# A third head of each attention step gets its mask from GpSimd instead of TensorE, from step 6 on

## What was changed

From step 6 on, GpSimd adds the mask to the bias tiles of heads 0, 1 and 2, instead of 0 and 1. TensorE's mask matmul for head 2 falls away in these ten steps; the one for head 3 stays. In these steps VectorE's first instruction waits until the products of head 2 are done as well, and each head waits for its own add of GpSimd.

```diff
-MASKS_FROM, POOL_HEADS = 2, (0, 1)
+MASKS_FROM, MASKS_MORE_FROM = 2, 6
...
         def on_pool(s, head):
-            return s >= MASKS_FROM and head in POOL_HEADS
+            return head < pool_heads(s)
+
+        def pool_heads(s):
+            return 0 if s < MASKS_FROM else 2 if s < MASKS_MORE_FROM else 3
 
         def pool_units(s, head):
 
-            return len(POOL_HEADS) * (s - MASKS_FROM) + POOL_HEADS.index(head) + 1
+            return sum(pool_heads(k) for k in range(s)) + head + 1
...
                 for s in range(MASKS_FROM, STEPS):
-                    for head in POOL_HEADS:
+                    for head in range(pool_heads(s)):
                         masked(s, head)
...
                 def bias_and_max(s, head):
-                    dve.wait_ge(scores_ready, GH * s + max(head, 1) + 1)
+                    dve.wait_ge(scores_ready, GH * s + max(head, pool_heads(s) - 1, 1) + 1)
                     if on_pool(s, head):
                         dve.wait_ge(bias_masked, pool_units(s, head))
```

## What the kernel has to compute

```python
x = _ln(src) * (1.0 + scale) + shift                   # S = D = 512
q = (x @ Wq + bq).reshape(B, S, N_HEAD, HEAD_DIM).transpose(0, 2, 1, 3)    # 16 heads of 32
k = (x @ Wk + bk).reshape(B, S, N_HEAD, HEAD_DIM).transpose(0, 2, 1, 3)
v = (x @ Wv + bv).reshape(B, S, N_HEAD, HEAD_DIM).transpose(0, 2, 1, 3)
scores = jnp.einsum('bhqd,bhkd->bhqk', q / math.sqrt(HEAD_DIM), k)
scores = scores + attention_bias
scores = jnp.where(src_mask, -jnp.inf, scores.astype(jnp.float32))
probs = jax.nn.softmax(scores, axis=-1).astype(v.dtype)
ctx = jnp.einsum('bhqk,bhkd->bhqd', probs, v)
```

## The kernel as it stood

| what | value |
|---|---|
| time, median of 3 runs | 296.68 us (296.62 to 296.98) |
| the profiled execution: its own time, its span | 296.23 us, 294.5 us (slowest core) |
| spans of the eight cores | 289.3 to 294.5 us |
| TensorE, matmuls | 270.6 us busy, 92% of the span |
| VectorE | 207.9 us, 71% |
| ScalarE | 156.0 us, 53% |
| GpSimd | 100.5 us, 34% |
| GpSimd's mask adds (L398) | 28, 32.5 us busy |
| TensorE's mask matmuls (L878) | 36 |

### Its profile

One profiled execution on the slowest core, in us unless ns is written; L12 is line 12 of the kernel. 1 busy time (PEld: TensorE's weight loads), 2 busy tenths in 40 slices (PEclk: granted clock), 3 DMA queues, 4 the chain that ended last, 5 costly groups with the idle time before them and its releaser, 6 DMA issues. The chain is left out here.

```text
span 294.5 us, 5485 instructions; the slowest of 8 cores (289.3 to 294.5 us)
## 1 busy us (share of the span) xinstructions
PE 270.6 (92%) x2046; PEld 205.3 (70%) x2046; DVE 207.9 (71%) x475; ACT 156.0 (53%) x318; POOL 100.5 (34%) x109
## 2 busy tenths in 40 slices
PE   7978999989799999698889978999999998999893
PEld 7967877766577677364657677888888877787431
DVE  3774656476758757998889944798784699566693
ACT  2753757486657775676667635546564122313413
POOL 1280400899995443330331110000000006382760
PEclk9998799999799999999999999999999999999999
DMA  7999996394929529280300005964408100110103
GB/s 144 310 298 313 375 324 243 118 226 166 253 100 294 201 98 303 111 288 9 136 2 0 4 0 108 309 228 145 141 2 280 43 0 0 37 40 0 37 0 142
DMA packets 14185, 42.90 MB, mean 146 GB/s; under 512 B 1336, under 2 KB 1860, under 8 KB 11984
## 3 DMA queue, kind: packets, MB, share of 16 engines
q1 hardware_dynamic: 14160, 42.57, 45.1%
HBM read 41.49 MB, written 1.05 MB: 144 GB/s over the span
## 5 line engine op out<-in xcount | busy, mean ns | idle before, releaser
L697 ACT ACTIVATE at_probs<-at_probs,at_neg_max 128x512 f32<-128x512 f32 x64 | 46.0, 720 | 28.6 <-DVE at_neg_max L551 28.3
L1044 PE MATMUL shared<-h_hi,weights 128*128 128x512 f32 (+1 forms) x152 | 42.1, 361 | 3.6 <-DVE h_lo L623 2.3
L889 PE MATMUL at_ps_p<-padded,at_probs 128*128 128x128 f32 x256 | 35.7, 278 | 7.7 <-DVE at_probs_t L561 6.9
L889 PEld LDWEIGHTS at_ps_p<-padded,at_probs 128*128 128x128 f32 x256 | 30.5, 143 | 17.4 <-ACT at_probs L697 7.3
L1543 PE MATMUL ff_acc<-weights,ff_act_hi 128*128 128x512 f32 x128 | 42.1, 409 | 0.0
L398 POOL TENSOR_TENSOR at_probs<-at_probs,at_masked_add 128x512 f32<-128x512 f32 x28 | 32.5, 1187 | 26.4 <-DMA at_probs<-in_fside_Bx16xSxS 26.4
L551 DVE CUSTOM_DVE_ANT_0 at_probs<-shared,at_probs 128x512 f32<-128x512 f32 x48 | 31.5, 686 | 12.0 <-PE shared L872 5.2
L1044 PEld LDWEIGHTS shared<-h_hi,weights 128*128 128x128 f32 x152 | 27.1, 188 | 8.5 <-issue 3.9
L834 PE MATMUL at_ps_m<-weights 128*128 128x512 f32 x108 | 29.9, 419 | 1.4 <-ACT weights L754 1.4
L707 ACT COPY at_probs_t<-at_ps_p 128x512 f32<-128x512 f32 x47 | 26.2, 578 | 6.1 <-PE at_ps_p L889 6.1
L1193 POOL TENSOR_TENSOR rstd<-moments,eps 128x1 f32<-128x1 f32 x4 | 0.8, 190 | 81.1 <-DVE moments L1322 81.1
(11 more groups left out here) (243 smaller groups left out, 554.9 us busy)
## 6 DMA issues: line engine op xcount, KB each, us to landing
at_probs<-in_fside_Bx16xSxS SPq DMA_DIRECT2D x16, 1024.0 KB, 7.3
raw<-in_L_cond_W SPq DMA_DIRECT2D x4, 1024.0 KB, 7.7
at_w_ada<-in_L_cond_W_ada SPq DMA_DIRECT2D x4, 512.0 KB, 10.1
at_raw_b<-in_L_cond_W SPq DMA_DIRECT2D x2, 1024.0 KB, 8.7
ff_raw<-in_L_cond_W SPq DMA_DIRECT2D x2, 1024.0 KB, 6.6
at_probs<-in_x SPq DMA_DIRECT2D x2, 512.0 KB, 7.9
at_probs_t<-in_L_cond_Wv SPq DMA_DIRECT2D x1, 1024.0 KB, 17.5
at_wo<-in_L_cond_Wo SPq DMA_DIRECT2D x1, 1024.0 KB, 11.3
```

Source lines behind the costliest of these rows:

```text
L697: nc.scalar.activation(tile_of(s, head), tile_of(s, head), ACT.Exp, scale=-1.0, bias=neg_max[s % 2][:, head:head + 1], accum_out=sums[s % ...
L889: last = nc.tensor.transpose(ps_p[u % 2][:, t * P:(t + 1) * P], tile_of(s, head)[:, t * P:(t + 1) * P], ident[:, :])
L1044: last = nc.tensor.matmul(shared.banks[i % SCORE_BANKS][:, tokens], lhs, rhs, start=(k == 0 and tokens.start == 0), stop=(k == len(pairs) ...
```

## Forecast, written ahead of the run

TensorE was taken to bound steps 7, 8, 9, 11 and 15, VectorE steps 6, 10, 12, 13 and 14. Saving 1.1 us and giving back 1.7 us made +0.6, shaded to +0.4: 297.1 us, range 295.6 to 298.4.

## Timing with the edit

New time over old: 1.0052, so slower.

| | before | changed |
|---|---|---|
| time, median of 15 runs | 296.86 us | 298.47 us |
| time against before, 95% interval | 1 | 1.0052 (1.0029 to 1.0074) |
| the profiled execution: its own time, its span | 296.23 us, 294.5 us | 299.93 us, 298.1 us |
| spans of its eight cores, and their mean | 289.3 to 294.5 us, 292.5 us | 290.8 to 298.1 us, 293.5 us |
| VectorE's waits for GpSimd's mask adds, 84 to 160 us | none | none |

The forecast was 297.1 us with a range up to 298.4 us, so the time lies just above it, and the kernel is slower beyond the interval.

The account below looks back on a forecast made before the run.

Parts of the forecast that it names:

- The way in which it would become slower: About five meetings in steps 6, 10 and 12 each cost VectorE half an add: 2.9 us against 1.1 saved; chance 0.35.
- A mask matmul is worth 0.23 us where TensorE sets the pace: TensorE, steps 7, 8, 9, 11 and 15: matmuls start 0.23 us apart, so dropping one in each saves 1.1 us.
- pauses of 0.3 us at most: TensorE's weight loads in steps 7, 8, 9, 11 and 15: read as sign that TensorE sets the pace there.
- GpSimd's adds are in time: Ten added GpSimd adds of 1.16 us: step 6's end near 81 us, VectorE wants them from 88 us.
- the wait for head 2's products is nearly free: VectorE's start of a step: the four heads' third products run together, so waiting for head 2's costs almost nothing.
- Three meetings of half an add: VectorE's SBUF-only operations stand behind GpSimd adds in steps 6, 10 and 12: 0.6 us each, 1.7 us given back.
- Shading the sum from +0.6 to +0.4 us: Final adjustment of the whole sum, +0.6 to +0.4 us, because the meetings depend on when transfers land.

## Looking back

### Why the prediction was wrong

It forecast no clear change: 1.1 us saved on TensorE, 1.7 us given back by VectorE, 297.1 us. The kernel took 298.47 us, 0.52% more than before. The way in which it would become slower was named, with 298.5 us and a chance of 0.35; that this figure fits is luck, as its parts (1.1 us saved, 2.9 us lost in steps 6, 10 and 12) did not come.

**The main cause.** GpSimd's third adds for steps 13, 14 and 15 run while VectorE is in steps 10 to 12, and hold up its casts, subtracts and 128x4 operations there, so that TensorE waits longer for VectorE's copy. With the third head in steps 13 to 15 alone, the mean span of the cores rose by 1.0 us (293.57 against 292.57 us) and steps 10 to 12 took 23.3 us (22.5 before); with it in steps 6 to 12 alone, the time was 0.9996 of before and steps 10 to 12 took 21.8 us. With the ten adds made but all mask matmuls left on TensorE, the mean span rose by 1.26 us, so the adds make the loss, and not the fewer matmuls or VectorE's changed wait.

Point by point:

- **A mask matmul is worth 0.23 us where TensorE sets the pace; 1.1 us saved in steps 7, 8, 9, 11 and 15.** The size is right, the sum failed. Steps 8 and 9 fell from 7.38 and 7.40 us to 7.16 and 7.24 us. With the matmuls dropped and no adds in their place, the mean span fell by 0.86 us. In the change GpSimd's adds met VectorE in steps that TensorE bounds as well: step 7 fell to 6.12 us on four cores but rose to 6.89 us on the other four (6.33 before), and step 11 rose from 6.34 to 6.64 us on the mean. In step 15 TensorE did not set the pace to the end: before, it stood for 0.86 us ahead of the context products, where the prediction had read pauses of 0.3 us at most; with the change this became 1.08 us on every core, and from step 15 to the feed-forward both kernels take 18.6 us. The five steps together gained nothing (0.1 us longer).
- **GpSimd's adds are in time, and the wait for head 2's products is nearly free.** Right: VectorE waits for no add after step 5, and steps 13 and 14 are longer by 0.03 us in the kernels that have that wait, and one mask matmul less, there, where the clock is 1.00.
- **Three meetings of half an add, in steps 6, 10 and 12, 1.7 us in all.** This step failed, in places and size. These three steps lost 0.8 us (0.1, 0.2 and 0.45). In step 6 next to nothing was lost: VectorE's operations were already lengthened there, by 2.17 us before and 2.29 us after. The rest of the loss came where the list had none: in step 7 two 128x4 operations took 0.75 and 1.20 us and delayed the copy that TensorE waits for, and steps 10 to 12 together, with step 11, lost 0.95 us (22.51 to 23.47 us). VectorE's lengthening over steps 6 to 14 grew by 2.8 us, from 5.5 to 8.3; most of that, 1.8 us, lies in steps 7 and 8, where it cost little. Shading the sum from +0.6 to +0.4 us went the wrong way.
- **The clock.** Left out of the sum. After some of TensorE's stands (2.43 us in step 10 of core 5) the granted clock was 0.78 over the next step, which took 7.66 us instead of 6.3. In the traced execution this hit three of eight cores in steps 11 to 13, and steps 6 to 14 took 68.1 us on these and 66.3 us on the other five. Before, three cores had such a fall in step 5, and over all runs the mean granted clock is 0.979 with the change and 0.980 before. So a fall costs its core about 1.3 us, but that falls make part of the loss is not shown.
- **One core was taken for the kernel.** The sum was made on one traced core, while the time is that of the slowest of eight, which differ: step 7 took 6.12 us on four of them and 6.89 us on the others. With the saving alone the mean core gained 0.86 us and the time nothing that shows (1.0010, 0.9976 to 1.0043).

What stays open: how much of the saving the change keeps. The adds alone took 1.0033 of before (0.9996 to 1.0069) and the whole change 1.0052 (1.0029 to 1.0074), in different sets of runs, and their mean spans are the same (293.65 and 293.63 us). The steps 6 to 14 of one execution each say that 0.8 us came back (67.8 to 67.0 us); times and mean spans do not show it.

The Trainium skill's page "SBUF — State Buffer", section "Who interferes with whom", states a rule that bears on this: a VectorE instruction with two SBUF inputs (beside a GpSimd instruction that reads SBUF), or a copy, cast or tensor_scalar in a two-port mode, contends with GpSimd for a shared pair of ports, which whoever issues first holds for its whole instruction while the other blocks. The traces agree on who is hit: casts, SBUF subtracts and 128x4 operations were lengthened (0.16 to 1.20 us), the 128x512 add from PSUM took 0.69 us with or without GpSimd, and the 128x4 reciprocal, with one SBUF input, 0.18 us at most. For the length of the wait the measurement decides: with GpSimd's adds cut into four, a cast took 10.90 us and waited through some 26 GpSimd instructions, not one, while a cast and a 128x4 operation beside the same row lost 0.26 and 0.31 us.

### What to carry to other kernels

Before giving work to an idle GpSimd, lay its busy stretch over VectorE's timeline and look for casts, subtracts, adds and tensor_scalars that touch SBUF only: each, however small, can wait for GpSimd, and it costs time where the engine that waits for VectorE has no slack. Do so for steps that another engine bounds, too: step 7 had no pause of TensorE above 0.37 us and still became longer on four of eight cores. Place such work by when it runs, not by which step it is for: seven of these ten adds cost nothing on balance (0.9996 of before, 0.9965 to 1.0026), and the other three made the loss. Cutting GpSimd's work into short instructions is no safe way to let VectorE in: in short rows it halved the waits (2.2 instead of 4.2 us), but beside a long row one operation stood for over 10 us on every core, and the kernel took 1.0449 of before.

### What the runs showed of the hardware that was not expected

- A row of GpSimd adds of 128x128 (0.40 us each, 48 in 19.2 us) held one VectorE cast of 0.42 us for 10.5 us, though a cast just before it, beside the same row, lost 0.26 us; a row of twelve adds of 128x512 (1.16 us each) held no cast for more than 0.96 us.
- VectorE's 128x4 add and tensor_scalar are held as long as its large operations (0.16 us became up to 1.20 us), but its 128x4 reciprocal never was (0.16 to 0.18 us in all runs traced).
- Ten f32 matmuls of 128x128 show as 20 weight loads and took 2.31 us.
